# A graph layer and a routed feed-forward on one core: W2 loads after the last ranks, the last row stored first, tokens copied before the first relu, two result banks, the last W2 copy in halves

## The diff under test

SyncE stores the last row tile before the late W2 loads; these begin when the rank counter reaches nine, three together, and the last two when the second gathered row tile has landed. ScalarE copies the second step's tokens before the first relu. The results of `down` alternate between two PSUM banks, and the last W2 copy is made in two halves. VectorE's check of the edge lists, on which the first seven W1 loads wait, moves from the last body of the first stage to its third, which is unrolled for that. In the second stage the last tile's products run in the order of the others, and the first tile's second transpose comes after all products of tile one.

```diff
@@ -396,14 +396,13 @@
                     store_row(i)
-                sp.wait_ge(s("sums_half"), 1)
-                for e in range(NT * H // (KC * H)):
+                store_row(NT - 1)
+                sp.wait_ge(s("sums_done"), NT)
+                sp.wait_ge(s("ranked"), NT - 1)
+                for e in range(W2_LATE):
+                    if e == W2_LATE - 2:
+                        sp.wait_ge(rows_got[1], 16)
                     load_w2(e)
-                sp.wait_ge(s("sums_done"), NT)
-                for e in range(NT * H // (KC * H), W2_LATE - 1):
-                    load_w2(e)
-                store_row(NT - 1)
-                load_w2(W2_LATE - 1)
             with sp.Else():
@@ -697,8 +696,8 @@
             later = w1_copy(1)
+            xs_evac(1)
             relu(0, own).then_inc(s("hT_ready"), 1)
-            xs_evac(1)
             xs_evac(2)
@@ -777,7 +776,7 @@
-            def body(i, first=False, second=False, final=False):
+            def body(i, first=False, second=False, third=False, final=False):
@@ -825,7 +824,7 @@
                                         ALU.subtract, ALU.mult).then_inc(s("xn_ready"), 1)
-                    if g == 7 and final:
+                    if g == 7 and third:
@@ -842,7 +841,8 @@
                 dve.wait_ge(x_loaded[i], 16)
-            with dve.Fori(2, NT - 1) as i:
+            body(2, third=True)
+            with dve.Fori(3, NT - 1) as i:
                 body(i)
@@ -955,6 +955,7 @@
                     wait_for(dve, s("x1_kept"), i)
+                    wait_for(dve, s("xn2_ready"), i)
                     dve.wait_ge(s("bias_added"), i + 1)
@@ -1115,7 +1116,7 @@
                 wait_for(dve, s("y_stored"), j * 16)
-                V.scalar_tensor_tensor(y_out, bankA[0][:, :], gate_s[:, j:j + 1], rows[:, j, 0:H], ALU.mult,
+                V.scalar_tensor_tensor(y_out, bankA[j % 2][:, :], gate_s[:, j:j + 1], rows[:, j, 0:H], ALU.mult,
                                        ALU.add).then_inc(s("y_ready"), 1)
@@ -1159,6 +1160,15 @@
             w2_copy(0)
+            def last_w2():
+
+                e = dve.value_load(exp_i[0:1, UN - 1:UN], min_val=0, max_val=NEXP - 1)
+                n = KC * H // 2
+                dve.wait_ge(s("y_half"), 1)
+                V.tensor_copy(w2s[:, 0:n], w2_sb[:, bass.ds(e * (KC * H), n)]).then_inc(s("w2s_half"), 1)
+                dve.wait_ge(s("y_done"), R - 1)
+                V.tensor_copy(w2s[:, n:], w2_sb[:, bass.ds(e * (KC * H) + n, n)]).then_inc(s("w2s_ready"), 1)
+
             for j in range(1, R):
@@ -1168,8 +1178,11 @@
                 add_b2(j - 1)
+                if j == R - 1:
+                    last_w2()
                 result(j - 1)
-                w2_copy(j)
+                if j < R - 1:
+                    w2_copy(j)
             add_b2(R - 1)
@@ -1359,17 +1372,14 @@
                     pe.wait_ge(s("lhs_ready"), i + 2)
-                    if i == NT - 1:
-                        for d in range(NT):
-                            last = partial(d, i % 2, range(1))
-                        last.then_inc(s("sums_half"), 1)
                     for d in range(NT - 1 if i == 0 else 0, NT):
-                        last = partial(d, i % 2, range(1 if i == NT - 1 else 0, 2))
-                        if d == (HB if i < NT - 1 else 1) and i >= 2:
+                        last = partial(d, i % 2)
+                        if d == HB and i >= 2:
                             join(i - 2)
-                        if d == (HB + 1 if i < NT - 1 else 3) and i >= 1:
+                        if d == NT - 1:
+                            last.then_inc(s("sums_done"), 1)
+                        if d == (NT - 1 if i == 1 else HB + 1) and i >= 1:
                             second_turn(i - 1)
-                    last.then_inc(s("sums_done"), 1)
                     if i >= 1:
@@ -1477,12 +1487,13 @@
-            def down(j):
+            def down(j, par):
                 e = expert_of(j)
...
                 pe.wait_ge(s("hT_ready"), j + 1)
-                wait_for(pe, s("y_ready"), j)
-                both(bankA[0], hidT, e * (KC * H), w2_sb, w2s).then_inc(s("y_done"), 1)
+                if not isinstance(j, int) or j >= 2:
+                    pe.wait_ge(s("y_ready"), j - 1)
+                both(bankA[par], hidT, e * (KC * H), w2_sb, w2s).then_inc(s("y_done"), 1)
@@ -1501,33 +1512,34 @@
             pe.wait_ge(s("w2_loaded"), 16 * NEXP)
-            down(0)
+            down(0, 0)
             h_turn(1)
...
                     up(m * 2 + par, par)
-                    down(m * 2 + (par - 1))
+                    down(m * 2 + (par - 1), 1 - par)
                     h_turn(m * 2 + par)
...
             up(R - 2, 0)
-            down(R - 3)
+            down(R - 3, 1)
             h_turn(R - 2)
...
             pe.wait_ge(s("hT_ready"), R - 1)
-            pe.wait_ge(s("y_ready"), R - 2)
+            pe.wait_ge(s("y_ready"), R - 3)
             both(bankA[0], hidT, e * (KC * H), w2_sb, w2s, 0, KC // 2).then_inc(s("y_half"), 1)
...
             e = expert_of(R - 1)
+            pe.wait_ge(s("w2s_half"), 1)
+            pe.wait_ge(s("hT_half"), 1)
+            pe.wait_ge(s("y_ready"), R - 2)
+            both(bankA[1], hidT, e * (KC * H), w2_sb, w2s, 0, KC // 2)
             pe.wait_ge(s("w2s_ready"), R)
-            pe.wait_ge(s("hT_half"), 1)
-            pe.wait_ge(s("y_ready"), R - 1)
-            both(bankA[0], hidT, e * (KC * H), w2_sb, w2s, 0, KC // 2)
             pe.wait_ge(s("hT_ready"), R)
-            both(bankA[0], hidT, e * (KC * H), w2_sb, w2s, KC // 2, KC).then_inc(s("y_done"), 1)
+            both(bankA[1], hidT, e * (KC * H), w2_sb, w2s, KC // 2, KC).then_inc(s("y_done"), 1)
```

More of the change, by code:

```diff
@@ L306, in build @@
             beta_rest lhs_ready alpha_done alpha_added hot_ready tiles_done bank_out turned turned_out
-            sums_checked checks_summed flag_ready dve_pre took took_slow counts_done counts_read sums_half sums_done x1_ready
+            sums_checked checks_summed flag_ready dve_pre took took_slow counts_done counts_read sums_done x1_ready
             x1_kept dve_fast dve_slow var2_ready std2_ready xn2_ready xn2_turned xT2_ready parts_done parts_out logits_done
@@ L312, in build @@
             beta_whole beta_stored wide_loaded slow_lists dve_lists col_ready got_rows wide_ready edge_summed slow_x1
-            w1s_ready w2s_ready""".split()
+            w1s_ready w2s_ready w2s_half""".split()
         S = {n: sem(n) for n in names}
```

## What the kernel has to compute

```python
def gnn(x, wc, wn, bias, src, dst):          # x: layernormed rows
    alpha, beta = x @ wc, x @ wn
    sums = segment_sum(beta[dst], src, num_segments=1250)
    counts = segment_sum(ones, src, num_segments=1250)
    return alpha + sums / counts[:, None] + bias

def ffn(x, Wr, br, W1, b1, W2, b2):          # x: layernormed rows
    probs = softmax(x @ Wr + br)             # 8 experts
    G, idx = max(probs), argmax(probs)
    h1 = relu(einsum('nh,ehf->nef', x, W1) + b1)      # W1, W2: 8 x 512 x 512
    eo = einsum('nef,efh->neh', h1, W2) + b2
    return G[:, None] * take_along_axis(eo, idx)

x = x + gnn(layernorm(x), ...)
x = x + ffn(layernorm(x), ...)
```

## Where the time went without the edit

| What | us |
|---|---|
| time, median of 3 runs (lowest, highest) | 342.35 (342.13, 344.68) |
| the profiled execution, its span | 343.18, 341.3 |
| busy: TensorE, VectorE, ScalarE, GpSimd | 320.2, 218.3, 195.9, 70.1 |
| row store, 257 KB, issue to landing, median of 10 | 3.6 |
| W2 load after beta, 1 MB, issue to landing, median of 5 | 11.1 |
| result store, issue to landing, median of the last two | 2.5 |
| TensorE busy, granted clock, DMA share from 197 to 209 us | 8.04 of 12.00, 0.77, 1.03 |
| TensorE busy, granted clock, DMA share from 222 to 232 us | 9.01 of 10.00, 0.83, 0.61 |
| TensorE busy, granted clock, DMA share from 232 to 240 us | 8.00 of 8.00, 1.00, 0.32 |

### Its profile

One profiled execution on the slowest core, in us unless ns is written; L12 is line 12 of the kernel. 1 busy time (PEld: TensorE's weight loads), 2 busy tenths in 40 slices (PEclk: granted clock), 3 DMA queues, 4 the chain that ended last, 5 costly groups with the idle time before them and its releaser, 6 DMA issues.

```text
span 341.3 us, 7475 instructions
## 1 busy us (share of the span) xinstructions
PE 320.2 (94%) x2029; PEld 177.3 (52%) x2030; DVE 218.3 (64%) x793; ACT 195.9 (57%) x545; POOL 70.1 (21%) x67
## 2 busy tenths in 40 slices
PE   7999999999999999899999959689999999999972
PEld 3557566576666657578777623333333433333320
DVE  3999999999999981456566637434444455544340
ACT  3978879789789877453543232325444455555420
POOL 1300000000000007600000003774333323333331
PEclk9999999999999999999999996989999999999999
DMA  7930000000000039996001497664112111111110
GB/s 225 370 94 0 3 0 0 0 0 0 0 0 0 0 109 388 386 386 214 31 33 62 99 393 242 201 186 124 56 59 61 51 51 61 51 61 47 62 50 0
DMA packets 16919, 35.47 MB, mean 104 GB/s; under 512 B 1798, under 2 KB 2602, under 8 KB 16894
## 3 DMA queue, kind: packets, MB, share of 16 engines
q1 hardware_dynamic: 13134, 24.40, 20.4%
q0 software_dynamic: 3616, 10.57, 10.0%
q10 hardware_dynamic: 144, 0.20, 0.3%
HBM read 29.98 MB, written 6.30 MB: 106 GB/s over the span
## 4 chain that ended last, share of the span: by engine, by line
PE 78%; issue 5%; DMA 4%; DVE 3%; POOL 1%; ACT 1%; POOLq 1%; ACTq 0%; DVEq 0%; SPq 0%
PE bankB L1467 15%; PE bankA L1467 12%; PE bankA L1283 12%; PE bankA L1220 10%; PE bankB L1245 10%; PE bankC L1264 9%; DMA node_rows<-xrow 3%; PE bankC L1490 2%; PE bankT L1458 2%; PE bankR L1203 1%; PE bankT L1310 1%; PE bankT L1231 1%; DMA mid<-node_rows,node_i 1%; PE bankR L1318 1%; PE bankA L1347 1%
## 5 line engine op out<-in xcount | busy, mean ns | idle before, releaser
L801 DVE TENSOR_SCALAR ring<-tabs,lists 128x280 bf16<-128x280 f16 x330 | 79.7, 286 | 1.2
L536 ACT ACTIVATE ring<-tabs,lane_half 128x128 bf16<-128x128 f16 x208 | 65.8, 394 | 0.0
L1283 PE MATMUL bankA<-beta,lhs 128*128 128x512 f32 x200 | 53.3, 405 | 0.0
L1467 PE MATMUL bankA<-w_sb,part 128*64 x112 | 50.6, 593 | 2.2 <-DVE xrow L1132 2.2
L1469 PE MATMUL bankA<-xrow,part 128*64 128x512 f32 x112 | 50.6, 593 | 0.0
L1220 PE MATMUL bankA<-ring 128*128 128x280 bf16 (+27 forms) x603 | 46.1, 228 | 0.5 <-DVE ring L801 0.5
L691 ACT COPY xrow<-w_sb 128x2048 f32 (+1 forms) x14 | 25.8, 1842 | 36.0 <-PE bankB L1469 29.0
L682 ACT ACTIVATE part<-bankC,b1T 128x64 f32<-128x64 f32 x112 | 24.6, 329 | 30.9 <-PE bankC L1490 30.0
L1220 PEld LDWEIGHTS bankA<-ring 128*128 128x128 bf16 x603 | 40.2, 97 | 3.6 <-DVE ring L801 0.9
L1283 PEld LDWEIGHTS bankA<-beta,lhs 128*128 128x128 f32 x200 | 35.3, 189 | 6.3 <-issue 0.2
L496 POOL DMA_INDIRECT result<-mid,out_i x14 | 24.6, 1758 | 65.6 <-DVE mid L1118 65.6
(11 more groups left out here) (170 smaller groups left out, 459.9 us busy)
## 6 DMA issues: line engine op xcount, KB each, us to landing
w_sb<-in_L_ffn_W SPq DMA_DIRECT2D x16, 1024.0 KB, 13.1
node_rows<-xrow SPq DMA_DIRECT2D x10, 257.0 KB, 3.6
xrow<-in_x SPq DMA_DIRECT2D x9, 256.0 KB, 7.1
w_graph<-in_L_gnn_wn SPq DMA_DIRECT2D x4, 256.0 KB, 5.9
w_graph<-in_L_gnn_wc SPq DMA_DIRECT2D x1, 1024.0 KB, 6.8
tabs<-tables POOLq DMA_DIRECT2D x1, 348.0 KB, 6.8
bias_b<-in_L_gnn_bias POOLq DMA_DIRECT2D x1, 256.0 KB, 5.5
mid<-node_rows,node_i POOLq DMA_INDIRECT x14, 3.9
```

Of the source, the lines that this page charges most:

```text
L536: last = nc.scalar.activation(ring[:, r, 0:P], iota16[:, 0:P], ACT.Sign, scale=-1.0, bias=lane_half[:, bass.ds(i * TPC + r, 1)])
L801: last = V.tensor_scalar(ring[:, r, P:OH], iota16[:, :], key[:, bass.ds(i * TPC + r, 1)], 1.0 if r in on_act else 2.0, ALU.is_equal, ALU.mult)
L1283: last = mm(bankA[par][:, :], lhs[:, par, d, :], beta[:, a, d, :], start=d == 0 and a == 0, stop=True, skip_group_check=True)
L1467: mm(bank[0:U, :], tokens[:, c * P:c * P + U], own[:, bass.ds(at + c * H, H)], start=c == 0, stop=c == KC - 1, skip_group_check=True)
```

## Measured

New time over old: 1.0165, so slower.

| | before | after |
|---|---|---|
| time, median (lowest to highest), us | 342.53 (342.13 to 344.68) | 348.65 (347.28 to 349.49) |
| ratio to before, 95% interval | | 1.0165 [1.0117, 1.0213] |
| the profiled execution, its span, us | 343.18, 341.3 | 349.19, 347.4 |
| TensorE busy, 222 to 240 us | 17.01 of 18.00 | 11.38 of 18.00 |

A forecast was written before the change was run, and what follows sets the result against it. The prediction took three serial stretches, not average load, to set the end where the change acts; 2.5 - 1.5 + 4 - 2 + 1.6 = 4.6 us saved gave 337.7 us, range 333.5 to 341.5.

The forecast's parts named there:

- node numbers earlier: Before the first row gather: storing the last row first and holding W2 until the ranks brings the routing result 2.5 us forward.
- first gather longer under W2: First row gather, 3.53 us before: W2 loads start just before it, so it was let grow by 1.5 us.
- copy before relu, to the end of the second W1 product: TensorE's 2.52 us wait for the token copy and some four slow matmul pairs behind it: copying first removes about 4 us.
- first W2 product, wait and clock: First second-layer product: it may wait for W2, which begins some 10 us later and shares engines with the gathers; 2 us back.
- end: Last product's 2.23 us wait for its W2 copy: halves and a second bank remove it; the single output buffer leaves 1.6 us.
- The three gains: Forecast savings: 2.5 us before the first gather, about 4 us from copying tokens first, 1.6 us at the last product.
- The moved check of the lists and the later transpose: Early W1 loads and the later transpose: about zero, since TensorE is busy all the time there.
- 5 MB of W2 share the engines with the gathers: 2 us back: W2 begins some 10 us later beside the gathers, so the first second-layer product may wait: 2 us lost.
- four slow matmul pairs: TensorE after the 2.52 us token wait: some four pairs 0.85 us apart, not 0.43, counted in the 4 us gain.
- The way to no gain: W2 lands after 226 us, the first second-layer product starts where it did, the gather gains nothing: near 342 us.
- The wait for the ranks: Holding W2 until the ranks, together with the early store, frees the last store and the node numbers: 2.5 us.

## Review

### Why the prediction was wrong

The main cause of the loss: five of the second-layer weight matrices (W2), 5 MB, begin to load about 10 us later than before, run beside the fourteen row gathers, and their last two are held until the second gathered row has landed. They are complete only at 230.8 us and copied by 233.4 us, while TensorE is ready for them at 227.7 us; it waits 5.82 us, and the first W2 product behind the wait takes 6.6 us and not 3.5, at the lower clock. With the old order of loads and the late store put back, and all else of the change kept, the ratio to before is 0.985 and not 1.0165. With only the hold taken away it is 0.995: the hold alone is worth 6.0 us by the medians and 7.2 us by the ratios.

The forecast was 4.6 us faster, 337.7 us (333.5 to 341.5); measured were 348.65 us, 6.1 us slower, by the spans of the two traces too. Term by term, from these traces:

| Term | forecast, us | measured, us |
|---|---|---|
| node numbers earlier | -2.5 | -2.96 |
| first gather longer under W2 | +1.5 | +3.37 |
| first W1 product at the lower clock | 0 | +2.01 |
| copy before relu, to the end of the second W1 product | -4 | -3.71 |
| first W2 product, wait and clock | +2 | +9.02 |
| end | -1.6 | -1.6 |
| sum | -4.6 | +6.1 |

**The three gains: right.** That the early store and the later W2 would bring the node numbers forward by 2.5 us, that the token copy ahead of the relu would save 4 us, and that halves and a second bank would save 1.6 us at the end, limited by the output buffer, all came within half a microsecond. Without the five late loads (five experts then use another's W2) the span is 333.4 us, about 8 us below before: the gains are real where the transfers do not stand in the way. The moved check of the lists and the later transpose are near zero, as said: the last normalized rows come at 196.04 us instead of 196.25.

**"5 MB of W2 share the engines with the gathers: 2 us back" was the step that failed.** The sharing was named; its size was guessed and not worked out; measured, the wait for W2 and the slow product behind it cost 9.0 us, and the first gather grew by 3.4 us and not by 1.5. An estimate by bytes would have shown it: 9.5 MB pass from 200 to 232 us in the kernel after, W2's 5.24 MB and 4.21 MB of gathers, at some 390 GB/s where the engines are full, so 24 us are needed. Started at 202 us and mixed with the gathers, W2 would be complete near 226 us: without the hold it was complete at 227.6, when 3.81 MB of gathers had passed beside it, with the hold at 230.8. Before, nearly all of W2 passed between 192 and 210 us, ahead of the gathers, while TensorE and VectorE finished the routing. The Trainium skill, "DMA: Bandwidth & Descriptors", section "Issuing engines are not separate DMA queues", says that transfers issued by different engines run on the same 16 DMA engines and interleave. The traces agree: the first gather, through GpSimd's queue, takes 3.57 us when the five loads of SyncE's queue are left out, and 7.02 us beside them when the new order alone is put into the kernel before.

**The hold was read as a detail.** The forecast quoted no price for the wait of the last two loads on the second gathered row. It makes the two transfers a chain: the gather is slow, 6.87 us, while the first three loads are under way, and the last two are issued only at 214.5 and 214.9 us. Behind that comes a dip in the transfers (a DMA share of 0.72 from 216 to 218 us, 118 GB/s in one slice of 0.8 us), which is not there without the hold (1.04 from 214 to 218 us).

**The clock was left out on the losing side.** The forecast counted the clock as a gain, four slow matmul pairs that go with the 2.52 us wait, but not as a cost of the new waits. After 5.82 us for W2 the first W2 product lost 3.0 us, at a granted clock of 0.57, and in the last four of its 6.6 us no transfer ran and no other engine worked. With 24 throwaway matmuls in that wait the ratio falls from 1.0165 to 1.006, the median by 2.2 us. The Trainium skill, "TensorE: Matmul & The Clock Gate", section "HAM oscillation", tells of a kernel in which a wait for a transfer lets the clock fall, so that the work behind it starts slow; the trace agrees, with 0.57 behind this wait. After a wait of 4.83 us for the first row the first W1 product lost 2.0 us; but with the old order of loads put back, where that wait was 1.17 us, it lost 1.7 us as well. So this term is measured, but it is not shown that the move of W2 caused it.

**The way to no gain was named, with too small a price.** The forecast said that W2 after 226 us would put the time near 342 us. With the hold alone taken away W2 came at 227.6 us and the kernel took 342.66 us, as that sentence had it. In the kernel after W2 came at 230.8 us; what was missing are the microseconds that the hold adds, and the clock after them.

**The wait for the ranks was credited with what the early store did.** The forecast held that both together bring the node numbers forward. With the last row stored first and W2 loaded at once, without any wait, the node numbers still come at 205.02 us, and the kernel takes 0.985 of before. It gains next to nothing on the gathers, since they still share the engines with W2 and the first row comes at 212.57 us; but it also loses nothing on W2.

### What to carry to other kernels

When a load is moved later to clear a path, add up the bytes that must pass between its new start and its first reader, all queues together, and divide by the rate that the trace shows for full engines; the price is the lateness against that reader's new, earlier time, not its old one. A wait that orders a load behind a transfer which that load's own predecessors slow down makes a chain; price it before it is added. A new wait of several microseconds on TensorE can have a second price, the slow matmuls behind it (3.0 us behind one of 5.82 us here), and should be counted as one term with it.

### What was not expected of the hardware

VectorE's stand-still at the start of the routing, which the profile puts down to no wait, lasts 4.64 and 5.08 us in the two kernels whose W2 loads begin at 191.7 us or before, and 1.75 to 2.54 us in the others, 2.31 us in the one whose loads begin at 196.9 us, half a microsecond into it. In these eight traces, one of each kernel, the longer stand-still goes with loads already under way when it begins; what it waits for, none of these runs shows.

The price of idle time on TensorE is not in proportion to it: a wait of 1.60 us before the first W2 product cost nothing more, while one of 5.82 us cost 3.0 us on top. Nor does the length of the last wait settle it: before the first W1 product 1.49 us cost nothing where the late loads were left out, and 1.17 us was followed by a granted clock of 0.50 from 215.5 to 218.5 us, 1.7 us lost, where the old order of loads was put back. What tells the two apart is not shown.
